# ScalarE's turned map rows move to VectorE, and sums and statistics change places

**Trace summary.** How to read it: one execution, slowest core, us unless ns; L and a number is a source line. 1 busy time by engine, 2 the same in 40 slices (tenths; PEclk the granted TensorE clock), 3 DMA queues, 4 the chain that set the end, 5 groups by cost and what they waited for, 6 DMA issues and landing times.

```text
span 3446.7 us, 55128 instructions
## 1 busy us (share of the span) xinstructions
PE 3136.2 (91%) x19742; PEld 2583.1 (75%) x19742; DVE 2542.3 (74%) x2989; ACT 2345.0 (68%) x3745; POOL 209.0 (6%) x376
## 2 busy tenths in 40 slices
PE   4648999899998999989998999989999899999998
PEld 2347778778797787876877787977878768887877
DVE  7967978689677897689776896868966888853040
ACT  3446877568676687657776586765877668765654
POOL 1001000100011000110000100010001100011001
PEclk9879999999999999999999999999999999999999
DMA  5354312823056321652227331472315622161002
GB/s 154 129 181 120 103 67 58 232 85 113 32 133 182 98 92 25 188 147 82 78 36 227 109 108 53 95 206 88 111 27 155 173 91 78 34 197 56 1 4 39
DMA packets 89062, 360.63 MB, mean 105 GB/s; under 512 B 15072, under 2 KB 15216, under 8 KB 88656
## 3 DMA queue, kind: packets, MB, share of 16 engines
q1 hardware_dynamic: 65600, 270.63, 24.2%
q0 software_dynamic: 23184, 86.33, 11.6%
HBM read 198.83 MB, written 150.99 MB: 101 GB/s over the span
## 4 chain that ended last, share of the span: by engine, by line
PE 49%; DVE 17%; issue 15%; DMA 9%; ACT 9%; POOL 0%; DVEq 0%; SPq 0%; ACTq 0%; POOLq 0%
PE banks L1139 10%; PE banks L1140 10%; DVE feat L847 9%; PE banks L1167 6%; DMA accs<-acc 5%; PE banks L1157 4%; PE banks L1231 4%; PE banks L1149 3%; DMA feat<-feats_d 3%; PE banks L1173 3%; PE banks L1174 3%; PE banks L1187 2%; DMA res<-in_x 2%; ACT ring L526 2%; DVE feat L1003 1%
## 5 line engine op out<-in xcount | busy, mean ns | idle before, releaser
L847 DVE SCALAR_TENSOR_TENSOR feat<-xin,wt,feat 128x1152 f32<-128x1152 f32 x1116 | 1502.4, 1410 | 25.1 <-ACT feat L578 23.2
L1139 PE MATMUL banks<-e_hi,wp_a 128*96 128x384 f32 x1728 | 617.7, 358 | 137.8 <-DVE x L949 79.8
L1140 PE MATMUL banks<-e_lo,wp_b 128*96 128x384 f32 x1728 | 612.4, 355 | 0.0
L1139 PE MATMUL banks<-e_hi,a_a 128*96 128x384 f32 (+1 forms) x1728 | 588.2, 341 | 0.0
L1140 PE MATMUL banks<-e_lo,a_b 128*96 128x384 f32 x1584 | 536.9, 339 | 0.0
L526 ACT ACTIVATE ring<-e_hi 32x777 fp32r<-32x777 f32 x552 | 470.0, 851 | 6.5
L1139 PEld LDWEIGHTS banks<-e_hi,wp_a 128*96 128x96 f32 x1728 | 298.8, 173 | 183.5 <-issue 124.9
L1167 PEld LDWEIGHTS banks<-mats,z 96*96 96x96 f32 x3072 | 314.9, 179 | 75.8 <-issue 46.1
L1167 PE MATMUL banks<-mats,z 96*96 96x96 f32 x3072 | 317.7, 262 | 20.8 <-ACT z L619 20.8
L1140 PEld LDWEIGHTS banks<-e_lo,wp_b 128*96 128x96 f32 x1728 | 299.4, 173 | 30.1
L1139 PEld LDWEIGHTS banks<-e_hi,a_a 128*96 128x96 f32 (+1 forms) x1728 | 279.5, 162 | 28.4 <-issue 1.2
(11 more groups left out here) (169 smaller groups left out, 5033.1 us busy)
## 6 DMA issues: line engine op xcount, KB each, us to landing
feats_d<-feat SPq DMA_DIRECT2D x160, 576.0 KB, 2.9
feat<-feats_d SPq DMA_DIRECT2D x160, 576.0 KB, 6.0
xin<-in_xp SPq DMA_DIRECT2D x48, 688.5 KB, 6.3
feat<-in_x SPq DMA_DIRECT2D x64, 432.0 KB, 5.4
res<-in_x POOLq DMA_DIRECT2D x96, 288.0 KB, 4.1
out<-x POOLq DMA_DIRECT2D x96, 288.0 KB, 3.2
out<-res POOLq DMA_DIRECT2D x96, 288.0 KB, 4.4
xin<-in_xp SPq DMA_DIRECT2D x48, 229.5 KB, 6.8
```

What stands on the lines that cost most here:

```text
L847: dve.scalar_tensor_tensor(out=dst, in0=src, scalar=wt[:, third(ch), d * KT + k:d * KT + k + 1], in1=dst, op0=ALU.mult, op1=ALU.add).then_ ...
L1139: pe.matmul(dst, w_a[0:lanes, t, :], rows(e_hi, a0, n, dx, lanes), start=(t == CENTRE_FIRST[0]), stop=False)
L1140: pe.matmul(dst, (w_a if lanes == C else w_b)[0:lanes, t, :], rows(e_lo, a0, n, dx, lanes), start=False, stop=False)
```

**Starting point.**

| what | value |
| --- | --- |
| time, median of 3 | 3445.56 us |
| the profiled execution's own time | 3448.3 us |
| its span | 3446.7 us |
| PE busy | 3136.2 us (91%) |
| VectorE (DVE) busy | 2542.3 us (74%) |
| ScalarE (ACT) busy | 2345.0 us (68%) |
| mean granted TensorE clock | 0.954 |
| ScalarE's evictions of the turned rows, line 638 | x192, median 634 ns |
| VectorE's taps, line 847 | x1116, 1502.4 us, mean 1410 ns |

**Reference program.**

```python
# L0, on xn = gn(x)
feats = [dwconv(xn, w) for w in (w_h, w_v, w_d45 * eye, w_d135 * anti)]  # 4 directions, 7 taps each
context = mean(feats ** 2)                      # per image, direction, channel
attn = softmax(leaky_relu(context @ w_att1.T) @ w_att2.T)   # over the directions
x = x + conv3x3(sum(attn * feats), w_proj)
# L1, on y = gn(x)
q, k, v = split(conv1x1(y, w_qkv)); q, k = softmax over pixels
context = einsum('bhdn,bhen->bhde', k, v)       # k against v over all pixels
out = conv1x1(einsum('bhde,bhdn->bhen', context, q), w_proj)
qf = ifft(conv1x1(gelu(conv1x1(fft(y).real, w_q1)), w_q2)).real
kf, vf = split(dwconv3x3(conv1x1(out, w_kv)))   # the kernel folds these into a dense 3x3 conv of q
attnf = softmax(l2norm(qf) . k * temperature)
x = x + conv1x1(attnf @ vf, w_projf)
```

**Change tried.** It has two parts. In the `kv` stage the eviction of the turned rows (`xrow`) goes from ScalarE, where it stood behind the two exponentials of each group, to VectorE, which does one after each tap from the third tap of unit 5 on; the pieces of ScalarE's units start seven evictions later (`UNIT_AT`); TensorE waits on one of two semaphores, by who evicts. In the last image, which has no taps beside it, VectorE does the 24 evictions in a row. Beside the conv of L0, VectorE's first three sums come one chunk or one group of statistics later, and the two `fg_low` of the spare lanes go behind the second and third group of statistics, with a sum ahead of each; sums now stand behind pieces 8, 16 and 21 of the statistics instead of 12 and 21.

```diff
--- before.py
+++ after.py
@@ -67,6 +67,8 @@
 AT_DFT2 = AT_KV + U_KV
 AT_E = AT_DFT2 + U_DFT
 USES = AT_E + U_E
+U_TURNED = U_KV // 2
+U_ACT = USES - U_MAX - U_TURNED
 
 DFT_ORDER = []
@@ -84,11 +86,13 @@
 TAPS = DIRS * (KT - 1)
 UNITS = 2 * NCH
 LEAD = 9
+TURN_FROM = 5
 EARLY_TAPS = 8
-UNIT_USES, UNIT_AT = 17, AT_ROWS + 5
+UNIT_USES, UNIT_AT = 17, AT_ROWS + 12
 assert UNIT_AT + (LEAD - 2) * UNIT_USES <= AT_E
-SUMS_AFTER = (0, 0, 0, 1, 1, 1)
-GN_AT = sum(SUMS_AFTER) + 2
+SUMS_AFTER = (0, 0, 0, 0, 1, 1)
+STAT_HOOKS = (7, 15, 20)
+GN_AT = sum(SUMS_AFTER) + len(STAT_HOOKS)
 HID_AT = 6
 UNITS_AFTER = (2, 5)
 assert HID_AT + 5 == NG - 1 and len(UNITS_AFTER) == UNITS - LEAD - 1
@@ -255,7 +259,7 @@
         stage_full = sem("stage_full")
         max_part = sem("max_part")
         q_max, q_factor = sem("q_max"), sem("q_factor")
-        stage_evac = sem("stage_evac")
+        stage_evac, xrow_made = sem("stage_evac"), sem("xrow_made")
         l1_small, l1_ps = sem("l1_small"), sem("l1_ps")
         kx_done, kx_copied = sem("kx_done"), sem("kx_copied")
         maxrow_ready, gram_done, l1_pow, l1_exp = map(sem, ("maxrow_ready", "gram_done", "l1_pow", "l1_exp"))
@@ -275,6 +279,14 @@
         def apart(eng):
 
             eng.sem_inc(waits_passed[eng.engine], 1)
+
+        def evicted(i, u):
+
+            g, turned = divmod(u - AT_KV, 2)
+            if 0 <= g < U_TURNED and turned:
+                return xrow_made, i * U_TURNED + g + 1
+            before = min(max(0, (u - AT_KV + 1) // 2), U_TURNED)
+            return stage_evac, i * U_ACT + u - U_MAX - before + 1
 
         def rows(buf, r0, n, dx=0, lanes=C):
 
@@ -600,12 +612,15 @@
                 for f, *args in work if part is None else work[part:part + 1]:
                     f(b, *args)
 
-            def stage(i, u):
-
+            def pace(u):
 
                 n, after = divmod(u - UNIT_AT, UNIT_USES)
                 if beside[0] is not None and 0 <= n < LEAD - 2 and after % 3 == 0:
                     unit_work(beside[0], n + 1, after // 3)
+
+            def stage(i, u):
+
+                pace(u)
                 act.wait_ge(stage_full, i * USES + u + 1)
                 return stage_ps[:, u % SLOTS]
 
@@ -634,8 +649,7 @@
                     ps = stage(i, AT_KV + 2 * g)[0:W, 0:TR * C].rearrange("p (r c) -> p r c", c=C)
                     act.activation(krow[:, g % VROWS], ps, ACT.Exp)
                     act.activation(z[:, :, g * TR:(g + 1) * TR], ps.rearrange("p r c -> p c r"), ACT.Exp).then_inc(stage_evac, 1)
-                    ps = stage(i, AT_KV + 2 * g + 1)[0:W, 0:TR * C].rearrange("p (r c) -> p r c", c=C)
-                    act.activation(xrow[:, g % VROWS], ps, ACT.Identity).then_inc(stage_evac, 1)
+                    pace(AT_KV + 2 * g + 1)
 
             def e_tiles(i, t0, t1):
 
@@ -862,6 +876,12 @@
                     dve.tensor_reduce(qneg[:, t:t + 1], stage_ps[0:C, (AT_E + t) % SLOTS, 0:TR * W], AX.X, ALU.max,
                                       negate=True).then_inc(q_max, 1)
 
+            def turned_rows(i, g):
+
+                dve.wait_ge(stage_full, i * USES + AT_KV + 2 * g + 2)
+                dve.tensor_copy(xrow[:, g % VROWS], stage_ps[0:W, (AT_KV + 2 * g + 1) % SLOTS, 0:TR * C]
+                                .rearrange("p (r c) -> p r c", c=C)).then_inc(xrow_made, 1)
+
             def e_tile(t):
 
                 return x1[0:C, t * TR * W:(t + 1) * TR * W].rearrange("p (r c) -> p r c", c=W)
@@ -923,7 +943,7 @@
                 dve.wait_ge(q_max, (i + 1) * U_E)
                 st(dve.tensor_reduce(nmax[:, 1:2], qneg[:], AX.X, ALU.min))
                 dve.wait_ge(q_factor, i + 1)
-                dve.wait_ge(stage_evac, (i + 1) * (USES - U_MAX))
+                dve.wait_ge(stage_evac, (i + 1) * U_ACT)
                 st(dve.tensor_tensor_reduce(junk[:, 0:U_E], zq[:], qfac[:], 1.0, 0.0, ALU.mult, ALU.add, l1v[:, 9:10]))
                 st(dve.reciprocal(l1v[:, 10:11], l1v[:, 9:10]))
                 st(dve.tensor_scalar(qfac[:], qfac[:], l1v[:, 10:11], l1v[:, 2:3], ALU.mult, ALU.mult))
@@ -1010,12 +1030,14 @@
                 dve.tensor_tensor(rows(e_lo, ch * CR, CR), whole, rows(e_hi, ch * CR, CR).bitcast(F32),
                                   ALU.subtract).then_inc(fg_ready, 1)
 
-            def start(b, between=lambda: None):
+            def start(b, between=lambda: None, spare_low=lambda t: None):
 
                 for n in range(XSTATS):
                     x_stats(b, n, n + 1)
-                    if n in (XSTATS // 2 - 1, XSTATS - XSTAT - 1):
+                    if n in STAT_HOOKS:
                         between()
+                        if n != STAT_HOOKS[0]:
+                            spare_low(STAT_HOOKS.index(n) - 1)
                 if first_image(b):
                     set_up()
                 group_norm_x(b)
@@ -1035,9 +1057,20 @@
                     chain(dve.tensor_reduce(nmax[:, 0:1], mx[:], AX.X, ALU.max, negate=True))
                     if first:
                         taps(b, 1, EARLY_TAPS + 2)
+                turned = [0]
+
+                def turn():
+                    if second and turned[0] < U_TURNED:
+                        turned_rows(i, turned[0])
+                        turned[0] += 1
+                if second and not first:
+                    for g in range(U_TURNED):
+                        turn()
                 if first:
                     for u in range(2, LEAD):
-                        taps(b, u)
+                        taps(b, u, hooks=[(n, turn) for n in range(3 if u == TURN_FROM else 1, TAPS // 2 + 1)] if u >= TURN_FROM else ())
+                    if second:
+                        assert turned[0] == U_TURNED
                     taken = [0]
 
                     def ahead():
@@ -1076,10 +1109,13 @@
                         fg_low(b, ch)
                         for _ in range(SUMS_AFTER[ch]):
                             sums()
-                    for t in range(NSPARE):
-                        fg_low(b, NCH + t)
                     if more:
-                        start(b + 1, sums)
+                        start(b + 1, sums, lambda t: fg_low(b, NCH + t))
+                    else:
+                        sums()
+                        sums()
+                        for t in range(NSPARE):
+                            fg_low(b, NCH + t)
                     while done[0] < NG:
                         sums()
                     group_norm(b, x1stats, gnx1_small, GN_SMALL, gnx1_ps, gnx1_pow, 2, x1par[:, None, :], x1_stat, (b + 1) * 2 * NG)
@@ -1102,11 +1138,11 @@
                 elif v < U_MAX:
                     pe.wait_ge(max_part, i * U_MAX + v + 1)
                 else:
-                    pe.wait_ge(stage_evac, i * (USES - U_MAX) + v - U_MAX + 1)
+                    pe.wait_ge(*evicted(i, v))
                 return stage_ps[:, u % SLOTS]
 
             def evacuated(i, u):
-                pe.wait_ge(stage_evac, i * (USES - U_MAX) + u - U_MAX + 1)
+                pe.wait_ge(*evicted(i, u))
 
             def keep_clock(n, bank):
 
@@ -1175,6 +1211,7 @@
                     last.then_inc(stage_full, 1)
 
             def ctx_rows(i, g):
+                evacuated(i, AT_KV + 2 * g)
                 evacuated(i, AT_KV + 2 * g + 1)
                 for r in range(TR):
                     last = pe.matmul(ctx_ps[0:C, 0:C], xrow[:, g % VROWS, r, :], krow[:, g % VROWS, r, :],
```

**After the run.** Faster: a run takes 0.98% less time than it did.

The changed kernel takes 3410.97 us (median of 4 runs, 3407.49 to 3417.47) against 3445.37 us in the runs of before beside it: a ratio of 0.9902, 95% interval 0.9885 to 0.9919, so 34 us or 1.0% faster. The profiled execution took 3407.49 us, its span is 3405.9 us, its mean granted clock 0.960 (0.954 before).

The account below looks back on a forecast made before the run. It took TensorE's waits for VectorE beside the conv of L0 as the loss to recover: 3445.6 - 49 - 4 = about 3393 us, likeliest 3398 since some may return as waits for DMA or group norm; range 3350 to 3446.

Parts of the forecast that it names:

- -49 us for the order beside the conv of L0: Conv of L0: the new order saves 7 us in each of seven steps, 7 x 7 = 49 us.
- -4 us for the rest: Kv stage: moving the eviction off ScalarE gains 0 to 1 us per image, 4 us in all.
- TensorE waits beside the conv of L0 because VectorE comes late: Conv of L0: TensorE executes 141 instructions in 40 us instead of some 234, losing about 16 us of a step.
- 13 us of VectorE's idle time less 6 for transfers: Conv of L0: filling VectorE's gaps gives up to 13 us; with DMA 0.72 to 0.83 busy, 7 us counted.
- VectorE has room for the 13 us before the q tiles, so this part is worth about zero: Kv stage: VectorE takes 24 evictions, 13 us, with room before the q tiles and 3 us to spare; at best 2 us.
- It can win 2 to 3 us over the stage: Kv stage: TensorE, already busy 19.15 of 20 us, can win 2 to 3 us over the stage's 50.
- The strongest way to the other side: VectorE's taps delay ScalarE's squares and TensorE's evictions, 10 us per step; conv gains 4: 3488 us; slower by over 0.2%: 0.13.
- the 4 us per step it was granted there: Conv of L0, in the forecast's slower case of 3488 us: DMA keeps the new order's gain to 4 us.
- the 15 us forecast: Kv stage: the eviction leaving ScalarE frees 24 x 0.63 = 15 us per image.

**Why the prediction was right, and where it was wrong.**

It forecast 3398 us (3350 to 3446) for a measured 3411: direction and size came out, but that they came so close is in part luck, since two errors worked against each other. Its sum was -49 us for the order beside the conv of L0 and -4 us for the rest; measured alone they are -67 and +29. The main cause of the 34 us gained is the new order; of the rest, the later unit pieces gave 33 us and the move of the evictions to VectorE took 66.

- **TensorE waits beside the conv of L0 because VectorE comes late, and the new order takes part of that away: right, and the main cause of the measured outcome.** With the new order alone the kernel took 3378.4 us against 3444.9. The stretch from the small matrices to the next maxima fell from 216.6 to 206.0 us in each of the six steps that begin a further image; TensorE executed 201 instructions in 40 us of it instead of 141. Its waits in such a step fell from 16.4 to 10.2 us and its time at half the clock from 17.8 to 7.5 us. The waits that went were not only for VectorE's sums: over the whole span TensorE waited 31 us less for ScalarE's `ring` rows, which follow VectorE's products, and 13 us less for the sums.
- **The size of this gain, 13 us of VectorE's idle time less 6 for transfers, was too small.** The forecast counted on 7 us in each of seven steps. With the order alone it measured 10.6 us in six steps and 5.1 us in the first image's step; the last step with a conv of L0, which begins no further image, gained 0.5 (5.4 in the full change; why, was not looked into). In the full change VectorE itself came to the end of the same work 9.1 us sooner in image 2, so some 4 of the 13 us were not won: the last products ahead of the first sum waited 2.29 and 2.16 us for their transfers, the new statistics 0.45 and 1.36 us. The forecast named the low clock as part of the loss, but priced nothing for its coming back with the shorter waits.
- **Which idle time mattered was left open, and reading it off VectorE's idle times would have misled.** The longest one, 6.58 us ahead of the first sum, goes when only the sums are moved, and that kernel took 3444.6 us against 3442.8. With only the spare-lane parts moved it took 3400.0. A conv block waits for the sum two blocks back, so what counts is when the sums come. Before, the fourth came 16.6 us after the third and TensorE stood 6.91 us for it. With only the sums moved the third came 14.7 us after the second and TensorE stood 7.03 us for that, and 4.38 us for the first, which came later. With the spare-lane parts moved the widest gap was 10.4 us, with both moves 8.9. What the first sum would have gained from an earlier residual, instead of a later place, was not tested.
- **"VectorE has room for the 13 us before the q tiles, so this part is worth about zero" is the step that failed.** The room was real: 15.8 of 20 us idle in the window ahead of the q tiles before, and 8.05 us left after. But it lay at the end of the stretch, and the taps are asked for in the middle of it. ScalarE squares each unit at a fixed number of evictions, in order with them; VectorE, at 1.79 us per tap and eviction instead of 1.33 per tap, had not finished the unit, ScalarE stood 4.60 and 5.02 us, and TensorE behind it lost its evictions and then its clock (0.83 to 0.84 in those windows, 1.2 GHz behind each stall). The order with later unit pieces but the evictions left on ScalarE took 3345.3 us: there the move alone costs 66 us. With the pieces every 19 evictions instead of 17 the full change took 3344.4 us, without a wait for squares in those stages: that shows the cause of the loss. It does not make the move a gain, since 3344.4 and 3345.3 us are the same.
- **The later unit pieces were not priced at all.** With the new order and ScalarE's evictions they are worth 33 us (3378.4 to 3345.3): the first DFT fell from 39.1 to 33.7 us per image, where ScalarE had stood 3.0 us before a square and TensorE 3.0 us behind it.
- **"It can win 2 to 3 us over the stage" was not reached, in any run.** The kv stage took 46.8 us before and 48.7 to 52.3 us with VectorE evicting. The 48.7 us are where the squares no longer stand in the way; the one long stall of TensorE left in that stage is the 2.7 us that it stands for the first turned rows, with the clock at 0.81 in the 18 us up to it and behind it. That starting the evictions one or two taps earlier would remove this was not tried.
- **The strongest way to the other side** (squares wait, the clock falls, 10 us per step lost, 3488 us) named the mechanism of the loss rightly. It cost 9.7 us per image against the same kernel without the move (194.1 and 184.4 us from the maxima to the small matrices); the time stayed on this side because the order gave more than the 4 us per step it was granted there, and the later pieces paid 33 us back.

**What to carry to other kernels.**

Idle time of an engine is room only where it lies: before work is moved onto an in-order engine, look at when each consumer asks for what the work will delay, and move those requests with it. In a ring of buffers read the spacing of the releases (here the sums), not the waits of the engine that makes them; removing the longest wait may only move the longest gap. And a change with two halves should be timed in halves: here the one hid that the other cost 29 us. Asking for the squares later (a unit every 19 evictions instead of 17, the first one eviction earlier) made the same two halves 67 us faster, and leaving the evictions where they were did as well.

**What the runs showed of the hardware that was not expected.**

**An eviction occupies its engine for less than its row says.** The rows of the turned rows' evictions, 96x384, have a median of 634 ns on ScalarE before and a mean of 550 ns on VectorE after. In a run of evictions ScalarE's rows begin 0.37 us apart, and VectorE's next tap begins 0.47 us after the copy. ScalarE's timeline of the kernel before:

```profile
1243.42 0.69 ACT L636 ACTIVATE z<-banks 96x384 f32<-96x384 f32 x1
1243.79 0.70 ACT L638 ACTIVATE xrow<-banks 96x384 f32<-96x384 f32 x1
1244.16 0.71 ACT L635 ACTIVATE krow<-banks 96x384 f32<-96x384 f32 x1
```

VectorE's timeline of the kernel after:

```profile
1206.71 0.55 DVE L882 COPY xrow<-banks 96x384 f32<-96x384 f32 x1
1207.18 1.41 DVE L861 SCALAR_TENSOR_TENSOR feat<-xin,wt,feat 128x1152 f32<-128x1152 f32 x1
1208.51 0.55 DVE L882 COPY xrow<-banks 96x384 f32<-96x384 f32 x1
```

A tap with an eviction takes VectorE 1.79 us, a tap alone 1.33, so an eviction 0.46. So the move took 24 x 0.37 = 9 us per image off ScalarE, not the 15 us forecast, and put 24 x 0.46 = 11 us on VectorE, not 13. The Trainium skill, "Perfetto Trace Analysis", section "Optimizing Scalar/DVE Operations", says that a profiled instruction's latency reaches into the next instruction, because the write acknowledgement overlaps with it; these rows agree that a row reaches into the next (0.69 us long, 0.37 apart); that the acknowledgement is the reason no run here shows.

**A stall of 2.4 us cost TensorE more than its own length again.** The stall of 2.42 us at 1203 us in the kernel after was followed by rows at 1.2 GHz, granted clock 0.50, until about 1211.7: three blocks of eight matmuls between 1205.5 and 1210.3 took 1.60, 1.28 and 1.28 us instead of 0.68, 2.1 us more for these three alone, and 6.8 us at half the clock in all, which by estimate lost half of that, 3.4 us. Not every such stall did this: behind one of 2.20 us at 1501.5 us the window from 1498 to 1508 us stands at 1.00.
